# Layer 1's grouped attention with small TensorE tiles: 32-row score tiles, 64-column value tiles, key mask on GpSimd

**Profile.** One profiled execution on the slowest core, in us unless ns is written; L12 is line 12 of the kernel. 1 busy time (PEld: TensorE's weight loads), 2 busy tenths in 40 slices (PEclk: granted clock), 3 DMA queues, 4 the chain that ended last, 5 costly groups with the idle time before them and its releaser, 6 DMA issues. The chain is left out here.

```text
span 1465.7 us, 22999 instructions
## 1 busy us (share of the span) xinstructions
PE 1258.4 (86%) x8418; PEld 829.9 (57%) x8440; DVE 944.1 (64%) x1796; ACT 608.1 (41%) x1127; POOL 511.8 (35%) x456
## 2 busy tenths in 40 slices
PE   4688877899987899959999999999789699995665
PEld 2455554466545777735656556655456377763343
DVE  2777764443523666737676776666679789985884
ACT  2477655443432566623333333233123244442333
POOL 4666642122222223313232232232266400002774
PEclk8799977999997999959999999999899899995899
DMA  3112000000001122232122222122000000000000
GB/s 132 39 34 56 2 1 1 1 1 1 1 1 33 33 65 66 65 133 94 58 75 65 63 71 64 67 71 68 7 1 1 1 1 1 1 1 0 15 15 29
DMA packets 53203, 52.63 MB, mean 36 GB/s; under 512 B 26778, under 2 KB 38884, under 8 KB 53092
## 3 DMA queue, kind: packets, MB, share of 16 engines
q1 hardware_dynamic: 52344, 50.90, 11.4%
q10 hardware_dynamic: 748, 0.26, 0.1%
HBM read 48.79 MB, written 2.36 MB: 35 GB/s over the span
## 5 line engine op out<-in xcount | busy, mean ns | idle before, releaser
L1810 POOL TENSOR_TENSOR moe_h_low<-moe_hid,moe_h_high 128x512 f16<-128x512 f32 x96 | 111.7, 1164 | 283.1 <-ACT moe_h_high L1937 283.1
L1937 ACT ACTIVATE moe_h_high<-moe_hid 128x512 f16<-128x512 f32 x96 | 60.4, 630 | 240.0 <-DVE moe_hid L2017 240.0
L2013 DVE SCALAR_TENSOR_TENSOR moe_tmp<-moe_slot_ps,moe_sg 128x512 f32<-128x512 f32 x96 | 66.1, 688 | 96.6 <-PE moe_slot_ps L1841 48.1
L1841 PE MATMUL moe_slot_ps<-moe_z_high,w_high 128*128 128x512 f16 x384 | 114.9, 381 | 0.0
L1841 PE MATMUL moe_slot_ps<-moe_z_low,w_high 128*128 128x512 f16 x384 | 114.7, 380 | 0.0
L1841 PE MATMUL moe_slot_ps<-moe_z_high,w_low 128*128 128x512 f16 x384 | 114.7, 380 | 0.0
L1850 PE MATMUL moe_out_ps<-w_high,moe_h_high 128*128 128x256 f16 x384 | 104.7, 273 | 1.0 <-POOL moe_h_low L1810 1.0
L1850 PE MATMUL moe_out_ps<-w_low,moe_h_high 128*128 128x256 f16 x384 | 104.7, 273 | 0.0
L1850 PE MATMUL moe_out_ps<-w_high,moe_h_low 128*128 128x256 f16 x384 | 104.7, 273 | 0.0
L336 POOL TENSOR_TENSOR rr<-rr,cst 128x32 f32<-128x32 f32 x16 | 87.2, 5449 | 2.6 <-issue 0.5
L2508 PEld LDWEIGHTS g_out_ps<-g_vk,g_probT 128*128 128x128 f32 x512 | 62.9, 200 | 29.5 <-ACT g_probT L2556 29.1
(11 more groups left out here) (365 smaller groups left out, 3234.5 us busy)
## 6 DMA issues: line engine op xcount, KB each, us to landing
moe_spread<-moe_routes SPq DMA_DIRECT2D x64, 192.0 KB, 2.7
moe_spread<-moe_routes SPq DMA_DIRECT2D x64, 128.0 KB, 2.9
moe_spread<-moe_routes SPq DMA_DIRECT2D x64, 64.0 KB, 2.6
x_up_raw<-in_L_ffn_w_dram SPq DMA_DIRECT2D x16, 192.0 KB, 2.8
x_up_raw<-in_L_ffn_v_dram SPq DMA_DIRECT2D x16, 192.0 KB, 3.6
x_down_raw<-in_L_ffn_w_dram SPq DMA_DIRECT2D x8, 384.0 KB, 4.7
X<-in_x_dram SPq DMA_DIRECT2D x4, 512.0 KB, 9.2
feed_raw<-in_L_attn_mem_w_dram SPq DMA_DIRECT2D x4, 512.0 KB, 6.6
```

The source lines that it names most:

```text
L1810: pool.tensor_tensor(h_low[:, b, :], hid[:, b, :], h_high[:, b, :], ALU.subtract).then_inc(lows, 1)
L1841: i = nc.tensor.matmul(slot_ps[:, b, x, :], ws[:, c, x, chunk_at(n)], zs[:, it % 2, c, :], start=k == 0, stop=k == 3 * C - 1)
L1937: act.activation(h_high[:, n % 2, :], hid[:, n % 2, :], ACT.Copy).then_inc(highs, 1)
L2013: dve.scalar_tensor_tensor(tmp[:, b, :], slot_ps[:, b, 1, :], H_SCALE / W_SCALE, sg[:, b, :], ALU.mult, ALU.mult).then_inc(taken, 1)
```

**Old kernel.**

| | us |
|---|---|
| time, median of 3 (lowest to highest) | 1467.86 (1465.7 to 1469.14) |
| the profiled execution: time / span | 1467.45 / 1465.7 |
| grouped attention of layer 1: first instruction / end of the last addition to X | 1150.36 / 1330.81 |
| start of its first exponent / start of its first transposes of probabilities | 1169.34 / 1170.49 |
| its last two units' values on TensorE, each | 3.63 |
| share of the whole span: PE / DVE / ACT / POOL busy | 86% / 64% / 41% / 35% |

**Computes.**

```python
def _L1_xattn_ref(q, k, v):            # q = layernorm(x), k = v = ctx_512
    QH, KVH = (32, 8)
    D = E // QH                        # 8
    G = QH // KVH                      # 4
    qh = q.reshape(b, s, KVH, G, D).transpose(0, 2, 3, 1, 4)
    kh = k.reshape(b, s, KVH, D).transpose(0, 2, 1, 3)
    vh = v.reshape(b, s, KVH, D).transpose(0, 2, 1, 3)
    scores = jnp.einsum('bkgsd,bktd->bkgst', qh, kh) * (1.0 / jnp.sqrt(jnp.float32(D)))
    attn = jax.nn.softmax(scores, axis=-1)
    out = jnp.einsum('bkgst,bktd->bkgsd', attn, vh)
    return out.transpose(0, 3, 1, 2, 4).reshape(b, s, E)
...
x = x + _L1_xattn_ref(_layernorm(x, axis=-1), ctx_512, ctx_512)
```

**Modification.**

- `z` is the normalised X, reordered so that columns go group, key head, width, with no zeros; ScalarE makes it (scale and bias from GpSimd) instead of VectorE, as two 128x128 transposes a tile instead of four.
- Scores: instead of two matmuls of a 128x128 weight tile with 512 moving columns a unit, eight matmuls of a 32x64 weight tile (32 rows: four key heads of one group; 64 columns: the tokens of one sequence) with 256 moving columns.
- Values: instead of eight matmuls of a 128x128 weight tile with 36 columns a unit, sixteen of a 128x64 tile with 18 columns.
- The key mask, 512 elements a partition as before, is multiplied on GpSimd instead of VectorE, two tiles ahead.
- Division: over all 128 partitions at once, one reciprocal and two products a unit (64 elements a partition each), instead of two reciprocals and two products on 64 partitions (128 elements each).

```diff
-        z = sc.sb("g1_z", [P, 2, QG, 2, LAT])
-        qT = sc.sb("g1_qT", [P, 2, QG, P])
-        kT = sc.sb("g1_kT", [P, NT, S])
-        kbd = sc.sb("g1_kbd", [P, 2, KVH, S])
+        z = sc.sb("g1_z", [P, 2, D])
+        qT = sc.sb("g1_qT", [P, 2, C, P])
+        kT = sc.sb("g1_kT", [P, NT, P])
+        kbd = sc.sb("g1_kbd", [P, 2, 2, 4, S])
...
+                def build_keys(t):
+                    if t >= 2:
+                        pool.wait_ge(scores, at(0, UN, 2 * t - 3))
+                    pool.tensor_tensor(kbd[:, t % 2, :, :, :], kT[:, t, :].rearrange("p (b k) -> p b k", b=2).unsqueeze(2).broadcast_to([P, 2, 4, S]),
+                                       K["head8"].unsqueeze(1).unsqueeze(3).broadcast_to([P, 2, 4, S]), ALU.mult).then_inc(keys, 1)
...
-                for it in range(NP):
-                    for k in range(PT):
-                        add(it, k)
+                for t in range(NT):
+                    if t + 2 < NT:
+                        build_keys(t + 2)
+                    add(t // PT, t % PT)
...
-                    for g in range(QG):
-                        i = nc.tensor.transpose(turn_ps[:, g * P:(g + 1) * P], z[:, k % 2, g, :, :].rearrange("p b l -> p (b l)"), ident)
+                    for c in range(C):
+                        i = nc.tensor.transpose(turn_ps[:, c * P:(c + 1) * P], z[:, k % 2, c * P:(c + 1) * P], ident)
...
-                    for g in range(2):
-                        i = nc.tensor.matmul(score_ps[:, u % 2, g, :], qT[:, u // 2 % 2, u % 2 * 2 + g, :],
-                                             kbd[:, u // 2 % 2, :, :].rearrange("p h k -> p (h k)"), start=True, stop=True)
+                    for c in range(C):
+                        for r in range(2):
+                            rows = slice((u % 2 * 2 + r) * 32, (u % 2 * 2 + r + 1) * 32)
+                            for b in range(2):
+                                half = slice(b * S, (b + 1) * S)
+                                i = nc.tensor.matmul(score_ps[half, u % 2, r, c * 4 * S:(c + 1) * 4 * S], qT[rows, u // 2 % 2, c, half],
+                                                     kbd[rows, u // 2 % 2, b, :, :].rearrange("p h k -> p (h k)"), start=True, stop=True, skip_group_check=True)
...
-                        dst = out_ps[:, 0:2 * OW].rearrange("p (b n) -> p b n", b=2)[:, :, hp * 2 * W:(hp + 1) * 2 * W]
-                        i = nc.tensor.matmul(dst, probT[:, u % 2, hp, :],
-                                             tile_at(vk, it * PT + u // 2)[:, :, hp % KP].rearrange("p a b r w -> p (a b) (r w)"),
-                                             start=True, stop=True, skip_group_check=True)
+                        pair = hp // 4 * 2 + hp % 2
+                        for b in range(2):
+                            half = slice(b * S, (b + 1) * S)
+                            i = nc.tensor.matmul(out_ps[half, hp * 2 * W:(hp + 1) * 2 * W], probT[:, u % 2, hp, half],
+                                                 vk[:, it * PT + u // 2, pair, b, :, :].rearrange("p r w -> p (r w)"),
+                                                 start=True, stop=True, skip_group_check=True)
...
+                def norm_x(t):
+                    if t == 0:
+                        act.wait_ge(rstds, 2 * once + 1)
+                    if t == PT:
+                        act.wait_ge(rstds, 2 * once + 2)
+                    if t >= 2:
+                        act.wait_ge(zturned, t - 1)
+                    act.activation(z[:, t % 2, :].rearrange("p (g h d) -> p g h d", g=QG, d=GD), Xt[:, t, :].rearrange("p (h g d) -> p g h d", g=QG, d=GD),
+                                   ACT.Identity, scale=rstd[:, 0, t:t + 1], bias=rstd[:, 1, t:t + 1]).then_inc(zready, 1)
...
-                    for b in range(2):
-                        dve.reciprocal(r(b), heads(b)[:, :, :, GD])
+                    dve.reciprocal(rec[:, u % 2, :], out_ps[:, 0:HP * 2 * W].rearrange("p (h w) -> p h w", w=W)[:, :, GD])
...
-                    for b in range(2):
-                        m = mix[b * S:(b + 1) * S, u // 2, :].rearrange("p (h g d) -> p g h d", g=QG, d=GD)[:, u % 2 * 2:u % 2 * 2 + 2, :, :]
-                        i = dve.tensor_tensor(m, heads(b)[:, :, :, 0:GD], r(b).unsqueeze(3).broadcast_to([S, 2, KVH, GD]), ALU.mult)
+                    m = mix[:, u // 2, :].rearrange("p (r h c e d) -> p r c h e d", r=2, c=C, e=2, d=GD)[:, :, :, :, u % 2, :]
+                    for c in range(C):
+                        i = dve.tensor_tensor(m[:, :, c], heads[:, :, c, :, 0:GD], r[:, :, c].unsqueeze(3).broadcast_to([P, 2, 4, GD]), ALU.mult)
```

More of the change, by code:

```diff
@@ L58 @@
 _at = 0
-for _name, _n in (("ident", P), ("causal", S), ("head16", 8), ("head4", 4), ("head8", 8), ("cos16", HD), ("sin16", HD),
+for _name, _n in (("ident", P), ("causal", S), ("head16", 8), ("head4", 4), ("head8", 4), ("cos16", HD), ("sin16", HD),
                   ("head2", 2), ("half_decay", 1), ("decay_q", 1), ("same_seq", P), ("cos128", P), ("sin128", P)):
@@ L73, in table_of_constants @@
     t["head4"] = (p[:, None] % S) // HD == np.arange(4)[None, :]
-    t["head8"] = (p[:, None] % LAT) // GD == np.arange(8)[None, :]
+    t["head8"] = (p[:, None] % 32) // GD == np.arange(4)[None, :]
     f = pos[:, None] * (1.0 / 10000.0 ** (np.arange(0, HD, 2, dtype=np.float32) / np.float32(HD))).astype(np.float32)[None, :]
@@ L2396, in layer1_grouped @@
         W, KP, PT = GD + 1, KVH // 2, 2
-        OW = HP * 2 * W
         NP = NT // PT
@@ L2400, in layer1_grouped @@
         tile_at = lambda a, t: a[:, bass.ds(t, 1)]
-        cst = sc.sb("g1_cst", [P, 2, NT])
+        cst = sc.sb("g1_cst", [P, 3, NT])
         st = sc.sb("g1_st", [P, NT, 6])
         mv = sc.sb("g1_mv", [P, NT, 2])
-        rstd = sc.sb("g1_rstd", [P, NT])
-        z = sc.sb("g1_z", [P, 2, QG, 2, LAT])
-        qT = sc.sb("g1_qT", [P, 2, QG, P])
-        kT = sc.sb("g1_kT", [P, NT, S])
-        kbd = sc.sb("g1_kbd", [P, 2, KVH, S])
+        rstd = sc.sb("g1_rstd", [P, 2, NT])
+        z = sc.sb("g1_z", [P, 2, D])
+        qT = sc.sb("g1_qT", [P, 2, C, P])
+        kT = sc.sb("g1_kT", [P, NT, P])
+        kbd = sc.sb("g1_kbd", [P, 2, 2, 4, S])
         vk = sc.sb("g1_vk", [P, NT, KP, 2, 2, W])
@@ L2437, in _ @@
                 pool.memset(cst[:, 1, :], 1e-5)
-                pool.memset(z[:, :, :, :, :], 0.0).then_inc(framed, 1)
+                pool.memset(cst[:, 2, :], -1.0)
                 pool.drain()
@@ L2441, in deviations @@
                     pool.wait_ge(stats, 2 * once + n)
-                    power(pool, rstd[:, some], mv[:, some, 1], cst[:, 1, some], cst[:, 0, some]).then_inc(rstds, 1)
+                    power(pool, rstd[:, 0, some], mv[:, some, 1], cst[:, 1, some], cst[:, 0, some])
+                    pool.tensor_tensor(rstd[:, 1, some], mv[:, some, 0], cst[:, 2, some], ALU.mult)
+                    pool.drain()
+                    pool.tensor_tensor(rstd[:, 1, some], rstd[:, 1, some], rstd[:, 0, some], ALU.mult).then_inc(rstds, 1)
+                def build_keys(t):
[3 more added lines that the diff above has]
+                                       K["head8"].unsqueeze(1).unsqueeze(3).broadcast_to([P, 2, 4, S]), ALU.mult).then_inc(keys, 1)
                 deviations(1, slice(0, PT))
+                pool.wait_ge(ctx_in, 1)
+                build_keys(0)
+                build_keys(1)
                 pool.memset(vk[:, :, :, :, :, :], 0.0)
@@ L2517, in _ @@
                 score(0, 1)
-                pe.wait_ge(framed, once + 2)
+                pe.wait_ge(framed, once + 1)
                 def steps(it, last=False):
@@ L2537, in _ @@
                 act.wait_ge(ctx_turned, 1)
-                for b in range(2):
-                    half = slice(b * S, (b + 1) * S)
-                    i = act.activation(kT[half, :, :], score_ps[half, :, :, :].rearrange("p x y (t k) -> p (x y t) k", k=P)[:, :, half], ACT.Copy)
-                i.then_inc(ctx_in, 1)
+                act.activation(kT[:, :, :], score_ps[:, :, :, :].rearrange("p x y (t k) -> p (x y t) k", k=P), ACT.Copy).then_inc(ctx_in, 1)
+                def norm_x(t):
[7 more added lines that the diff above has]
+                                   ACT.Identity, scale=rstd[:, 0, t:t + 1], bias=rstd[:, 1, t:t + 1]).then_inc(zready, 1)
                 def q_in(it, k, first=False):
@@ L2546, in q_in @@
                         act.wait_ge(scores, at(it, UN, 2 * k - 3))
-                    act.activation(qT[:, k % 2, :, :], turn_ps[:, :].rearrange("p (g t) -> p g t", g=QG), ACT.Copy).then_inc(qT_in, 1)
+                    act.activation(qT[:, k % 2, :, :], turn_ps[:, 0:D].rearrange("p (c t) -> p c t", c=C), ACT.Copy).then_inc(qT_in, 1)
                 def exponent(it, u):
@@ L2556, in bring @@
                     act.activation(probT[:, u % 2, :, :], probT_ps[:, :, :].rearrange("p c (h q) -> p (c h) q", q=P), ACT.Copy).then_inc(probT_in, 1)
+                norm_x(0)
+                norm_x(1)
                 q_in(0, 0, True)
```

(15 more changed lines are left out.)

**Predicted.** TensorE was taken to bound grouped attention; fifteen tiles at 2.15 us (32), the start (some 4) and the last two units (about 1.3 each) summed to 38.6, kept as 37: 1431 us, 8 in 10 between 1421 and 1446.

**Outcome.** Slower: a run takes 0.69% more time than it did.

The changed kernel takes 1476.98 us (median of 5, 1474.69 to 1478.77) against 1466.19 us before (median of 5): the ratio is 1.0069, 95% interval 1.0057 to 1.008. It is slower by 0.7%, where 2.5% faster was forecast.

What follows compares the result with a forecast made beforehand.

Steps and rivals of the forecast that it cites:

- a less busy TensorE: Grouped attention: stretches granted a lower clock, for which the summed gain of 38.6 us was cut to 37.
- the small tile's 0.67 us: Sixteen score records of 128 columns already in this kernel; doubled by columns, at most 1.3 us for the new scores.
- Scores were forecast at 1.05 us: Grouped attention's scores, sixteen records of 32*64 tiles with 256 columns: 1.05 us instead of 1.88, about 0.8 off.
- Values were forecast at 1.13: Grouped attention's values, 32 records of 128*64 tiles: 1.13 us as in the cross attention, instead of 1.98, 0.85 off.
- The start was to gain 4 us: Start of grouped attention: some 4 us gained, from a shorter wait for z and the mask not behind VectorE's statistics.
- The last two units' values: End of grouped attention: the last two units, at a lower clock, were to gain about 1.3 us each.
- The forecast's pace: Grouped attention's loop: 2.15 us off each tile's 9.66, about 7.5 us a tile, set by the loop, not an engine.
- the 0.5 us a tile: Normalisation moved from VectorE to ScalarE: no longer holds back the maximum, about 0.5 us off every tile.
- VectorE's work: VectorE in the new loop: about 6.9 us a tile, maxima and subtractions 5.1, divisions 1.7.
- The rival named in the forecast: Row and column tiles of scores don't overlap: 3.76 us a unit, 11.8 a tile, kernel some 1500; slower given 0.03.

**Why the prediction was wrong.**

**The step that failed: the granted clock of the new loop.** The forecast took every duration at 2.4 GHz and set aside 1.6 us for "a less busy TensorE" at a lower clock. In fact the stage ran at a mean of 0.57 of full speed, against 1.00 before, and at 1.2 GHz scores, values and transposes take 1.98, 1.90 and 1.97 us a unit: a tile took 11.71 us, where 7.5 was forecast and 9.66 was the figure before. This is the main cause of the slowdown, and it was shown by adding work: with eight more dense 128x128 matmuls a unit, a filler whose results nobody reads, the clock stood at 1.00 in the profiled execution, a tile took 8.14 us, and the kernel took 1435 us, against 1477 for the change as it stands and 1466 before. Where the clock did not return, it was not faster: four executions took 1435, 1447, 1483 and 1483 us, in the order of their mean clocks (0.930, 0.922, 0.894, 0.894).

**Which part loses the clock: the half of the change that has the 32x64 score tiles.** With the values put back to full tiles and the small scores kept, the clock was still 0.59 and the kernel took 1515.5 us. With the small value tiles and the dense 512-column scores the clock was 1.00 and the kernel took 1452.1 us. The smaller z (two 128x128 transposes a tile fewer), its normalisation on ScalarE and the mask on GpSimd came with the score tiles in every run and were not tried apart from them. The score tiles are by far the largest of these on TensorE: the transposes are 0.3 us of work a tile, the dense scores 3.8 us. That it is the tiles is argued from this, and not shown by a run.

**Why "busy" misled.** PE's busy share says nothing of this: in the changed kernel PE was busy 145.29 of 150 us at 0.57, with the value tiles alone 108.99 of 120 us at 1.00. Issuing the small scores twice kept PE busy for 40 us without a gap, and the clock stood at 0.50 throughout. The forecast also leaned on layer 0's attention, whose 32x64 scores run at full clock. There they stand among dense projections, 128x128 tiles with 512 columns. In the kernel before, a stretch of that stage, and its dense group between 150 and 200 us:

```profile
140.00:160.00 20.00, 16.87 (x182) 11.32 (x178) 15.49 (x30) 14.35 (x32) 12.03 (x9) 1.00 0.00 1
```

```profile
L557 PE MATMUL qk_ps<-wqkv,hT 128*128 128x512 f32 x20 | 9.9, 618 | 0.0
```

The row from which the forecast took the small tile's 0.67 us (sixteen records of 128 columns) proves its duration at full clock, not that a loop of such tiles is granted it. Whether the projections are what keeps the clock up there was not tried.

The Trainium skill, "TensorE: Matmul & The Clock Gate", section "What's actually happening", says that the array's clock is throttled by default and released by how busy TensorE has been. Read as the profile's busy share, this case contradicts it: 40 us at a 100% busy share were run at 0.50. That what TensorE does counts, and not only that it is busy, is what the runs show: eight matmuls of 224 columns over the full array, 0.94 us a unit, took the stretch to 1.00, and 1.7 us more a unit in small score tiles left it at 0.57.

**What waits have to do with it.** At full clock the new loop makes TensorE wait for the copy of the probabilities, and each of its three short stretches at full clock ended soon after a wait of 1.57 us. The stretches ended in the same way with the values put back (waits of 0.82 us), with the scores issued twice (0.70) and with the values issued twice (0.63). With the dense scores left alone a wait of 1.04 us, and waits of 0.54 us in every tile, did not end it; with four dense matmuls added, waits of 0.58 us in every tile were followed by one fall, soon made good. So a wait doesn't decide by itself, but in a loop of small score tiles without added dense work a fall followed each one, and the eight added matmuls also closed these waits. How much of their effect is that and how much their own work, the runs don't separate. Waits can't be why the clock stays low between the stretches: with the scores issued twice TensorE was busy for 40.00 of 40 us at 0.50.

**What held: the durations of the new tiles.** Scores were forecast at 1.05 us a unit from the same tile with half the columns; at full clock they took 1.09. Values were forecast at 1.13 from the cross attention; they took 1.11. The Trainium skill, "TensorEngine Tiling (Array Packing)", section "Key Properties", says that different tiles can load and multiply in parallel. The trace agrees: sixteen records of 256 columns in 1.09 us, where in series, at the 0.47 us of a 512-column record, they would need 3.76.

**What held in direction but not in size.** The start was to gain 4 us and gained 8.1 (from 20.1 us to 12.0), since the first exponent no longer stands behind VectorE's statistics and masks. The last two units' values gained 1.73 us each (3.63 to 1.90, both at the low clock), not 1.3. Against these gains the tiles at 1.2 GHz took back 18.5 us between the first transposes and the last addition.

**The forecast's pace was too short at full clock too.** 7.5 us a tile is not reached with filler: with four dense matmuls a unit, 0.56 us each time, a tile took 8.02, and TensorE still waited 0.58 us for a copy in one unit of two. Without filler the clock never stayed up for a whole tile, so the pure figure stays open. The term in doubt is the 0.5 us a tile that was taken off for moving the normalisation away from VectorE: with the value tiles alone, and normalisation still on VectorE, a tile took 8.91 us, and the shorter scores (1.88 to 1.09) would bring that to about 8.1, an estimate that leaves next to nothing for the move. The 1435 us of the best execution with filler lies near the forecast's 1431 partly by luck: fifteen tiles at 8.14 instead of 7.5 us cost about 10 us, and the start gave back 4 more than forecast. VectorE's work was put at 6.9 us a tile and was 5.8 (86.14 of 120 us, with eight dense matmuls added), which changed nothing. The rival named in the forecast, small tiles that don't overlap, did not occur.

**What stays open.** With the filler the full clock was not had in every execution: with eight matmuls two of four took 1483 us, with four one of four took 1497. What would make it certain was not tried, and no run shows why the clock rises at some moments in the loop of small tiles and not at others. For a kernel to keep, only the value tiles alone were both faster and steady (1450.83 to 1452.76 us).

**What to carry to other kernels.**

When a change replaces full-array, many-column matmuls by small tiles, forecast it at both clock levels: here the forecast's 7.5 or the measured 11.7 us a tile decided the sign, and a tile's price read elsewhere at full clock doesn't say which holds. After a change read the granted clock of the stage before the busy shares, since a TensorE at half clock looks fully busy. Split such a change: the half that left the dense scores alone (small value tiles, division over all partitions) gave nearly 1% by itself, with the clock untouched.

**What the runs showed of the hardware.**

More TensorE work made the kernel faster: eight added dense matmuls a unit turned 1477 us into 1435 in the profiled execution, though two executions of four took 1483. Work of the same engine in 32x64 tiles had no such effect: 3.69 us of scores a unit left the clock at 0.57. And the clock held at 1.00 with PE idle 9% of the time, in single waits of at most 1.04 us, while the scores were dense; in the loops of small scores without added dense work each stretch at full clock ended soon after a wait, the shortest 0.63 us.
